# The first mixture's second expert weights read from one SBUF table at register addresses instead of streamed with every tile

### Which function is being tuned?

```
x = x + attn0(norm(x)); x = x + xattn0(norm(x), ctx)
# first mixture ("f"): attention over 4 rows of 128, then 512-wide experts, 8 of them, two per token
moe = 0
for e in range(8):
    h = relu(tok @ w1[e].T + b1[e]) @ w2[e].T + b2[e]
    moe = moe + combine[:, e:e+1] * h          # combine: softmax gates of the top 2
x = x + norm(tok + moe)
x = x + attn1(norm(x)); x = x + mix1(norm(x), ctx, itok)   # mix1: dense, all 8 experts, weights "wx"
# second mixture ("g"): same shapes, top 2 of 8
x = x + sum_k weights[:, k] * (relu(xs @ W1[sel] + b1[sel]) @ W2[sel] + b2[sel])
```

### Which lines change?

`WX` is filled at first with the second weights of all eight experts of the first mixture (`wf2`, 4096 columns), and with `mix1`'s weights (`wx`) only after the first mixture's last tiles. A tile's load in the first mixture is cut to 644 of 1156 columns. TensorE reads the tile's expert number from `EID` into a register of its own, right behind the up products, and takes the second operand of the four down products from `WX` at an address made of it. The second mixture's tiles are computed as before. The order strings of phase "last" are new for all engines; its steps are the same but for the one that loads `wx`.

```diff
+WF_N = 512 + 4 + 128
...
     "last": {
         "pe":
-            "013123120013230113132003101212002113011300223100321102212203330211013221001123303120011213230223213110330100212221333310100212232311233102000303001011"
...
+            "331122100230130311123003101212002310112312301003201120222103332011031202011132303102121132300231223331011201002122333301121222303133120020003031001201"
...
-        l_wa0, l_wa1, l_ws, l_wh = [Load(nc, k) for k in ("wa0", "wa1", "ws", "wh")]
+        l_wa0, l_wa1, l_ws = [Load(nc, k) for k in ("wa0", "wa1", "ws")]
+        l_wh = Load(nc, "wh", 2)
...
-                        e.dma_start(B.we[n_ % 2], {"f": wf, "g": wl}[y][bass.ds(x_ * 128, 128), :]).then_inc(*l_wt.inc(q))
+                        if y == "f":
+                            e.dma_start(B.we[n_ % 2][:, 0:WF_N], wf[bass.ds(x_ * 128, 128), :]).then_inc(*l_wt.inc(q))
+                        else:
+                            e.dma_start(B.we[n_ % 2], wl[bass.ds(x_ * 128, 128), :]).then_inc(*l_wt.inc(q))
...
                 i.then_inc(*sig.inc(q, "t_up"))
+                if y == "f":
+                    if q == tiles[0]:
+                        e.wait_ge(l_wh.sem, 16)
+                    if q == tiles[0] or part(q) > part(q - NS):
+                        e.wait_ge(*sig.at(part(q), "r_id"))
+                    w2 = 512 * e.value_load(EID[part(q) % NH][0:1, q - T0[part(q)]:q - T0[part(q)] + 1], min_val=0, max_val=7)
...
-                    i = e.matmul(ps(s, 0)[:, 0:128], B.h[:, 128 * f:128 * f + 128], w[:, 644 + 128 * f:772 + 128 * f], f == 0, f == 3)
+                    d = WX[:, bass.ds(w2 + 128 * f, 128)] if y == "f" else w[:, WF_N + 128 * f:WF_N + 128 * f + 128]
+                    i = e.matmul(ps(s, 0)[:, 0:128], B.h[:, 128 * f:128 * f + 128], d, f == 0, f == 3)
...
+        def sp_mix(e):
+            yield
+            for q in range(T0[NH] - NS, T0[NH]):
+                e.wait_ge(*sig.at(q, "t_dn"))
+            e.dma_start(WX[:, :], wx).then_inc(*l_wh.inc())
+            yield
+
...
-            e.dma_start(WX[:, :], wx).then_inc(*l_wh.inc())
+            e.dma_start(WX[:, :], wf2).then_inc(*l_wh.inc())
             in_order("last", "sp", [sp_loads(e, s) for s in range(NS)] + [sp_stores(e, s) for s in range(NS)] + [sp_ctx(e)]
-                     + [sp_out(e), sp_rows(e), sp_back(e)])
+                     + [sp_out(e), sp_rows(e), sp_back(e), sp_mix(e)])
```

More of the change, by code:

```diff
@@ L205 @@
         "pe":
-            "013123120013230113132003101212002113011300223100321102212203330211013221001123303120011213230223213110330100212221333310100212232311233102000303001011"
-            "120213320030112300102000231123221332011231232222222322232223323333332323333222322222232223232333333302323322322222201022222321313321233333232222222032"
-            "231222233333131003303333330022101122222223323222203333013311232333130111101231113111232102031300111132211123301230223300000000310001111112000010211110"
@@ L209 @@
[L209 to L220, removed]
@@ L221 @@
-        "act":
[L222 to L228, removed]
@@ L229 @@
-        "dve":
[L230 to L237, removed]
@@ L238 @@
-        "pool":
[L239 to L243, removed]
+            "331122100230130311123003101212002310112312301003201120222103332011031202011132303102121132300231223331011201002122333301121222303133120020003031001201"
@@ new lines @@
+            "101321203030213110001221300023102221321122222333222232223223333333222322233233323322233332222233330223332322221022232022232213331133223233222222202332"
+            "213233310203333231103333302220012222222332122320333111311333113223032132330031111131112202110131313221120031302032200011001003011331121000020111100000"
+            "001322111000030033011111112010200011110000301311100011000110000111100001100000000000111001100330000100000311122111110030333300011110100033300030022110"
+            "100111101110022233332010303332001133222333111110330022302020212221112200012221000112223313333303000330311311132233200230202220221120033213230333111300"
@@ new lines @@
+            "022001133200311122112103310022001022333002111330333000222111201211113322302333221122210010220010323200001122330011113003330000001111100102222202110010"
+            "333200231132130000102020110020002322000300110000311220022012210200221332113002011321332100021220210111201211233221212022201101331332233302330302223323"
+            "032003233333231132133003200011100010100220103300300021121223330033010030220103031310022202222113200022320221130112231233112221122212213321331131122312"
+            "133111312221231321133213023233110312303022311132102122303103223110222122002123212212212330011222003202201123331102310203212021113112202103010010222002"
@@ new lines @@
+            "003230023001312311021321330012111211331332300320332231133122222332003200003330220303223203223022230233303022021112332031100222333100323001000310013300"
+            "012200130100103113200311001131133111013310010333130113331001000333331322313132123332222212232122221211132232322222332211212211222223332222223311110001"
+            "122000122201110200002031131001103320011312200000320000111113110022133002333303333003211100101200222330113131113002213301031101000000011113330331233323"
+            "332111113322003301000222200311211000222000033323031330000032200023323333302000011322222211033001023330330000113330033320221222220020033221112030022002"
@@ new lines @@
+            "333330331133332222113313311123100333330133311133322003110133302102111312222223311003011120020030322200020002221123330102222222200201100222331131311111"
+            "2221212003100022113302131100112222000330020111000303310002211111111333332333233111102311110331131033213310333311133331311333",
+        "act":
+            "111333100022203112301133030102111200223001123322311121001000331012212220002113330321120023211330032112002323332233110011112233100111223311122212333000"
+            "440230011002211113032303001231113200211231322111332220002333320323200211300221103000300211230032222133332222100333322223333220013302210133022103310014"
+            "401010330012213302321030122301231030211320201300000011100111002222220101001221002133312331310020202112000032230000030311022013022112032312321001331220"
+            "002200111102212012212003301133330220303032223223003233233211323200000111020112120003300210111220333133101300303221331100232232220003220031122133212112"
+            "122213311311332211312223122132033122232301103003222201111122310300313221100122221122112211332002220021102333133021320111221031303001022202203230032133"
+            "021212033211212121333003332231122323320002230003230230222320303230044020223311100111233320033130001101330301011031003221130330111331011110033013313130"
+            "033313331133221231131233112332112001330201130310442310310203230120330123023231301123020201321031202101331313",
@@ new lines @@
+        "dve":
+            "111133300003122212003312203111120000112222003331311212031311120003222133000321111223023332110366666666222666663330006610623600111123302116621322221123"
+            "332233132322323000320223213112321200313320112300023121332221000210333310223312001302202103312300122020313313120031061066016666606160660666666160166033"
+            "016613600103226016032160321362130623021601263310610326322062013630162103203106231213120203102013444455540000551114441004042225551120501225333203100100"
+            "555205124443300320411112201220555502530434440402250055503110500021033335423144425554100152425021222444201403322225554325013115444322003120034101113132"
+            "332005553404440110314233331105222202333000010330000220111121423223333113251222212222212331131111222300103111122310022222321110110022300320331321121133"
+            "331230022222112333120222021003322021322010333313000111120100033222203126666666663666632260002636266300231116333123023333000032011122223330011003310111"
+            "110233333113010000103316333022213221121113221333312323262116133610020130100626162031603310066266130132310010313613602200162366031620330223030130322210"
+            "02333031213103312310322102100230232144402555121021034442130013244455511031313155523444310355513444555444555444555444555",
@@ new lines @@
+        "pool":
+            "223300111031322011110002220333231111110002223311100312202333333222200030111188887799898911889700019978669970869811170007222233300073766222333662226333"
+            "766769786877766697977988668697869699879887964444455555444440005455001115445540110422245514225145333255533000555544355524111444222455555554443400044554"
+            "500053335550044554045544402225544544222455445111222544550005411144433341112443335533222315000000111400333322222222211102111112220100033311113333322233"
+            "222222233300011100022200011103333331100013322213311133300088887789896786668111979833397787698766776689996788666978989986696986797674449555588554444444"
+            "7694955595477554444445555444475544555555444444555555444444555555444444555555444444555555",
@@ L244 @@
```

(22 more changed lines are left out.)

### Where does the old version spend its time?

One profiled execution on the slowest core, in us unless ns is written; L12 is line 12 of the kernel. 1 busy time (PEld: TensorE's weight loads), 2 busy tenths in 40 slices (PEclk: granted clock), 3 DMA queues, 4 the chain that ended last, 5 costly groups with the idle time before them and its releaser, 6 DMA issues.

```text
span 2278.4 us, 66815 instructions
## 1 busy us (share of the span) xinstructions
PE 1924.7 (84%) x27216; PEld 1591.2 (70%) x27216; DVE 1581.6 (69%) x4301; ACT 1220.2 (54%) x2811; POOL 960.2 (42%) x1176
## 2 busy tenths in 40 slices
PE   6789898899889988899899688576699999897982
PEld 4667676677767767677667587566477888697882
DVE  7578678787778877788667735674888666844232
ACT  6346765578755776467674445133344554443541
POOL 3542336413553224542255345341877222234466
PEclk9999999999999999999998799788799999999996
DMA  4000000000000000000010175896011000027994
GB/s 143 7 4 2 1 2 6 5 2 1 3 5 5 2 1 3 5 4 2 1 39 20 23 247 154 194 265 219 20 29 29 4 9 8 4 87 261 338 306 125
DMA packets 98050, 147.33 MB, mean 65 GB/s; under 512 B 32017, under 2 KB 72465, under 8 KB 97489
## 3 DMA queue, kind: packets, MB, share of 16 engines
q1 hardware_dynamic: 88656, 124.43, 17.1%
q0 software_dynamic: 9088, 18.63, 3.5%
HBM read 126.43 MB, written 16.58 MB: 63 GB/s over the span
## 4 chain that ended last, share of the span: by engine, by line
PE 55%; DVE 23%; issue 8%; ACT 7%; POOL 5%; DMA 2%; SPq 0%; POOLq 0%; DVEq 0%; ACTq 0%
PE PS L2118 5%; PE PS L2102 5%; PE PS L680 4%; PE PS L1587 3%; PE PS L1593 3%; PE PS L1066 3%; DVE mx L1060 3%; POOL GOT L1745 2%; DVE P L1062 2%; PE PS L1042 2%; PE PS L1166 2%; PE PS L1081 2%; PE PS L1183 2%; PE PS L1145 2%; PE PS L1031 2%
## 5 line engine op out<-in xcount | busy, mean ns | idle before, releaser
L2132 ACT ACTIVATE wh<-PS,we 128x128 f32<-128x128 f32 x624 | 175.7, 371 | 232.8 <-PE PS L2102 232.5
L2000 POOL DMA_INDIRECT wx<-x,INV x156 | 154.4, 989 | 203.1 <-PE PS L2109 106.5
L1060 DVE TENSOR_REDUCE mx<-PS 128x8 f32<-128x512 f32 x256 | 175.0, 684 | 59.3 <-PE PS L1042 30.2
L2102 PE MATMUL PS<-wxT,we 128*128 128x128 f32 x1248 | 174.4, 287 | 46.8 <-issue 39.2
L646 POOL TENSOR_TENSOR xrs<-xrs,Cs 128x2 f32<-128x2 f32 x112 | 78.7, 702 | 320.5 <-DVE xrs L638 319.4
L2118 PE MATMUL PS<-we,wh 128*128 128x128 f32 x1248 | 177.5, 286 | 22.9 <-DVE wxT L2150 21.1
L2102 PEld LDWEIGHTS PS<-wxT,we 128*128 128x128 f32 x1248 | 159.4, 201 | 53.3 <-issue 52.5
L1066 PE MATMUL PS<-Cs,P 128*128 128x128 f32 x1024 | 161.2, 291 | 34.6 <-ACT P L1482 21.5
L1062 DVE TENSOR_TENSOR P<-PS,mx 128x512 f32<-128x512 f32 x256 | 177.1, 692 | 8.8
L2118 PEld LDWEIGHTS PS<-we,wh 128*128 128x128 f32 x1248 | 160.1, 198 | 32.2 <-DVE wxT L2150 29.4
L1509 POOL TENSOR_TENSOR km<-qk,Cs 128x1024 f32<-128x1024 f32 x64 | 121.1, 1898 | 128.3 <-ACT qk L1469 49.6
(11 more groups left out here) (352 smaller groups left out, 5075.7 us busy)
## 6 DMA issues: line engine op xcount, KB each, us to landing
we<-in_wf SPq DMA_DIRECT2D x78, 578.0 KB, 5.4
we<-in_wl SPq DMA_DIRECT2D x78, 578.0 KB, 6.5
yf<-wy SPq DMA_DIRECT2D x78, 64.0 KB, 5.2
ys<-wy SPq DMA_DIRECT2D x78, 64.0 KB, 5.3
x<-X SPq DMA_DIRECT2D x32, 128.0 KB, 1.9
R<-in_wa SPq DMA_DIRECT2D x1, 3072.0 KB, 14.5
wx<-x,INV POOLq DMA_INDIRECT x156, 5.4
X<-in_x SPq DMA_DIRECT2D x4, 512.0 KB, 14.8
```

The lines of the kernel that those rows point to most:

```text
L1060: e.tensor_reduce(A.mx[r], S3, AX, ALU.max).then_inc(*o.inc())
L2000: e.indirect_dma_start(out=WB[s].x[q // NS % NX], out_offset=None, in_=x1[k], in_offset=bass.IndirectOffsetOnAxis(ap=INV[k % NH][:, q - T0 ...
L2102: i = e.matmul(ps(s, 1)[:, 128 * f:128 * f + 128], w[:, 128 * f:128 * f + 128], B.xT, True, True)
L2132: i = e.activation(B.h[:, 128 * f:128 * f + 128], ps(s, 1)[:, 128 * f:128 * f + 128], ACT.Relu, bias=w[:, 512 + f:513 + f])
```

### What were the times without the change?

| | |
|---|---|
| time, median of 3 runs | 2274.89 us (2272.03 to 2278.03) |
| the profiled execution's own time | 2280.87 us |
| its span | 2278.4 us |
| busy: TensorE matmul / VectorE / ScalarE / GpSimd | 84% / 69% / 54% / 42% |
| weight loads of the first mixture | 78 of 578.0 KB, landing after 5.4 us in the median |
| weight loads of the second mixture | 78 of 578.0 KB, 6.5 us |
| first mixture's tiles | about 1300 to 1580 us of the span |
| second mixture's tiles | to about 2240 us |

### What was expected?

TensorE was taken to idle, partly for weights, from 1440 to 1500 us and be nearly full from 1500 on; 2275 - 30 (gaps 20, gather 3, fuller engines 7) + 11 (register reads) = 2256 us, 2228 to 2290 eight times in ten.

### Did it help?

The edit cost 1.8% of the run time.

The changed kernel takes 2315.10 us in the median of 8 runs (2305.01 to 2320.41), against 2273.47 us (2265.63 to 2278.03) for the kernel before in 8 runs on the same chip: 1.0184 times as long, 95% interval 1.0163 to 1.0205. It is slower by some 42 us; 2256 us was forecast.

What follows compares the result with a forecast made beforehand.

Steps and rivals of the forecast that it cites:

- The new orders I count as nothing, give or take 10 us.: Whole last phase: the new step orders, also in stages the weights don't touch, were put at 0, give or take 10 us.
- 20 us of the issue gaps are weights that had not landed.: First mixture's tiles: issue gaps of 4.17, 3.71 and 15.18 us, 23 together, read as late weights; 20 us counted as gain.
- Fuller engines at the end of the first mixture: From 1500 us on, where TensorE is nearly full: 7 us of gain from fuller engines and clock.
- The price of a register read: TensorE, first mixture's tiles after 1400 us: 0.2 us beyond what up products hide, 56 tiles, 11 us of cost.
- The strongest way to the slow side: Each of 78 reads holds a full TensorE about 0.7 us: 55 us against 30, 2300 us; slower by over 0.3% had 0.24.
- The sum for the table alone: First mixture: 30 us off for gaps, gather and fuller engines, 11 us on for register reads; new orders counted as nothing.

### Why was the prediction wrong?

**The main cause** is the new order of the steps, not the table. The table with its shorter loads and register reads, run in the old orders, takes 2261.1 us against 2276.2 for the kernel before: 15 us faster. The new orders alone, on the kernel before, take 2337.1 us: 61 us slower. Both together measured 42 us slower; the two effects don't simply add, which would give 46. With the table in place the new orders cost 54 us (2315.1 against 2261.1). Of these, 38 us fall behind the first mixture, where no load and no product of the tiles has changed: with the new orders kept up to there and the old ones from there on, the changed kernel took 2277.1 us instead of 2315.1. The other 16 us fall in the stages up to there. In the traces the 38 us are the second mixture's stretch, from the dense mixture's last product to the last down product: 185.3 us before and 221.7 after.

**"The new orders I count as nothing, give or take 10 us."** This is the step that failed. The prediction knew that every engine's string was new over the whole of the last phase, in stages that the weights don't touch, and allowed 10 us for it. The runs show 54 us with the table and 61 us without it in the place of that zero. The second mixture was the place to be careful: from 2060 to 2220 us TensorE was busy 140 of 160 us at a DMA share of 0.92, so there was little slack for an order that lets either of them wait. After the change TensorE was busy 126 of 160 us there and the data rate fell from 313 to 259 GB/s.

**How an order costs this** is shown in part. In the second mixture's stretch TensorE had the same work before and after, but was without work for 49.1 us instead of 28.2, and busy for 172.6 us instead of 157.1, at a granted clock of 0.94 instead of 0.98. So about 21 of the 36 us are waiting and about 15 us are the same work taking longer, at a lower granted clock in the mean. How much of the 15 us is the clock was not separated, and why the clock was lower is open: with the second mixture's loads cut by 44%, the new orders ran at 0.97 with 37.2 us without work and the old ones at 0.93 with 19.4, so it doesn't simply follow that time.

Of the waiting, a little is for weights. SyncE issues the loads of four streams in one fixed sequence, and each load waits until the tile that last used its buffer is done, so a stream that is late can hold up the loads of the others behind it. SyncE's waits of this kind rose from 41.5 to 74.1 us, though tiles that finish late for another reason would show in the same way. With 44% less to load in that stage, the stretch's surplus under the new orders fell from 38.3 to 18.3 us. That looks like half of the loss, but it isn't shown to be: the extra time without work fell only from 19.2 to 17.8 us, and the gap between the whole kernels only from 61 to 52 us. What stays with cheap loads are TensorE's waits before the down products: 19.3 us for copies of the next tile's rows, where it waited 10.2 in the old order, and 6.6 us unnamed instead of 0.4. Taking the new order on TensorE, ScalarE and VectorE alone, with SyncE in the old one, was worse still (2316.5 us, a stretch of 238.2), and giving SyncE the matching one brought 16 us back (2300.3); GpSimd's order made no difference to that stretch (222.5 against 221.7 us). Which single steps in the strings do it was not tried.

**"20 us of the issue gaps are weights that had not landed."** The gain was of the right kind, but most of it was looked for in the wrong place. The largest gap, 15.18 us of TensorE's idle time from 1477.3 us, was counted as time that fewer bytes would give back. With 44% fewer bytes in the old orders it was still there, 16.34 us long:

```profile
1456.47 2.05 PE L2130 MATMUL PS<-WX,wh 128*128 x16 [0.25 <-DVE wxT L2162]
1474.86 3.75 PE L2107 MATMUL PS<-wxT,we 128*128 128x128 f32 x16 [16.34 <-issue]
```

SyncE's issues in the kernel before show what fills it (start, us, instruction):

```profile
1463.15 0.68 SPq L2065 DMA_DIRECT2D PGb<-pos  x1
1463.89 2.06 SPq L2066 DMA_DIRECT2D X<-x  x1
...
1475.49 4.63 SPq L2065 DMA_DIRECT2D PGb<-pos  x1
1480.16 0.82 SPq L2066 DMA_DIRECT2D X<-x  x1
1481.03 4.93 SPq L2293 DMA_DIRECT2D gcx__386<-in_ctxk  x1
...
1488.36 0.36 SPq L2038 DMA_DIRECT2D we<-in_wf  x1
```

From 1463.2 to 1488.4 us SyncE issues nothing but the reading back of the tokens and positions and some gate inputs, eight and four transfers, and no weight load. The tiles wait for the issue of their load, not for its bytes, and the table doesn't touch this. What the table did gain came ahead of the gap. Up to it, from the first tile's up products on, those products waited 19.6 us, for loads that the trace names (7.2 us) or for nothing named (12.4 us), and with the table and the old orders 5.8 us. The gap began 19 us earlier (1458.5 against 1477.3 us), and so did the end of the first mixture (1559.6 against 1578.7); 5 of these 19 us were there before the first tile's up product (1306.6 against 1311.4 us), which the change doesn't explain.

In the changed kernel itself the gap is gone: its new orders set weight loads between the transfers of the reading back, and TensorE's longest single wait from 1430 to 1500 us is 6.98 us. In return its down products in the first mixture waited 28.0 us for copies, against 13.4 us with the table and the old orders.

**Fuller engines at the end of the first mixture.** The idle time there was put at 7 us of gain. With the old orders TensorE was busy 19.88 of 20 us at full clock from 1540 to 1560 instead of 16.81, at another place of the same work; but from the gap's start to the end of the first mixture both took 101 us, so this is no term of its own:

```profile
1540.00:1560.00 20.00, 19.88 (x174) 19.52 (x172) 4.88 (x18) 11.32 (x40) 0.00 (x0) 1.00 0.57 157
```

**The price of a register read.** It was put at 0.2 us for 56 reads, 11 us in all. With constant addresses in place of the reads the kernel took 2255.4 us instead of 2261.1, some 6 us for 78 reads, with overlapping intervals, so it may be less. The 0.2 us stood on no row of a trace, and the term was too high by 5 us or more. The strongest way to the slow side was named as reads of 0.7 us each, with 2300 us as its time; the time did go over that, but not by the reads.

**The sum for the table alone** was 19 us of gain, and it measured 15 us: 2261.1 us where 2256 was forecast. That part came out nearly right, in part by luck: its largest single term, 15 us of one gap, gave nothing back, while the smaller waits for weights ahead of it gave back 14 us where some 8 us stood in the sum. The whole forecast missed on what was taken as zero.

### What carries over to other kernels?

When a change comes with a new order of the whole program, the order is a change of its own: run each of the two alone before either is judged. A wait of the busiest engine with no releaser is not yet a wait for bytes; look at the issuing engine's row of the trace for what it did between the two loads. And where one engine issues the loads of several streams in a fixed sequence, its order has to match that of the engine that uses them: with the old order on SyncE and the new one on TensorE the second mixture's stretch took 238 us, against 188 and 222 us with either order on both.

### What did the runs show of the hardware that was not expected?

Issuing a transfer is not always short. In the kernel before, a load of 64 KB (`gcx`) took SyncE 4.93 us to issue at 1481.0 us, and the next of the same kind 0.47 us at 1486.5 us. The twelve issues from 1463.2 us on took 23.9 of 25.2 us, and no weight load was issued until they were through. What sets the long ones apart from the short ones was not tried. The Trainium skill, in "DMA: Bandwidth & Descriptors", section "Issuing engines are not separate DMA queues", says that starting transfers costs the sequencer a time that is usually small relative to the transfer itself. This trace agrees for the issues of 0.35 to 0.47 us, beside 3.8 us to the landing of such a load. It differs for those of 2 to 5 us, and there the measurement decides.

In that part of the kernel the data rate was low with the DMA engines busy: 176 GB/s at a DMA share of 0.93 from 1480 to 1500 us, against 311 GB/s at 0.88 from 1540 to 1560 us. From 1440 to 1500 us 8478 of 15265 packets were under 512 bytes, and from 1540 to 1560 us 850 of 3248. And a matmul whose second operand stands at a register address was as long as one at a fixed address (276 ns in the median after the change, 275 ns before it).
